# A second layer with three batches in work, unrolled: moments by bn_stats, 128-column ScalarE steps, gates as channel scalars, and the expert gate on the up rows

## The diff under test

The gate of the experts is multiplied into the up rows, once a batch, on GpSimd; x is added in the bank by a product with the identity, so the expert stage writes x itself. The second layer's weights are loaded during the experts. Its modulation is made in rows on all partitions (shift and scale of the first norm) and in columns (the others). Means and variances come from bn_stats and bn_aggr on VectorE, a tile at a time, and the norms are applied by ScalarE steps of 128 columns with a scale and a bias for each token. The gates are scalars for each channel inside the products with the scan and with r. The loop over batches is unrolled: an iteration holds the front of batch b + 1, the scan of batch b and the mixing of batch b - 1. The output leaves in halves of a batch.

```diff
+            for dst, src in later_loads:
+                sp.dma_start(dst[:], src).then_inc(x_back, 16)
+            sp.wait_ge(x_back, 16 + 16 * len(later_loads))
...
-                nc.scalar.activation(hc[:, bass.ds(2 * u, 2), :], turn_bank[:, 0:256].rearrange("p (q d) -> p q d", q=2), ACT.Copy, scale=1.0 / W_SCALE).then_inc(out_read, 1)
+                nc.scalar.activation(x2[:, bass.ds(2 * u, 2), :], turn_bank[:, 0:256].rearrange("p (q d) -> p q d", q=2), ACT.Copy).then_inc(out_read, 1)
...
+                pe.wait_ge(gated_ready, u + 1)
                 for q in range(2):
+                    nc.tensor.matmul(turn_bank[:, q * D:(q + 1) * D], ident[:], x2[:, 2 * u + q, :], start=True, stop=False)
                     for e in range(8):
-                        mm = nc.tensor.matmul(turn_bank[:, q * D:(q + 1) * D], z[:, e, q, :], up[:, e, :], start=(e == 0), stop=(e == 7))
+                        mm = nc.tensor.matmul(turn_bank[:, q * D:(q + 1) * D], z[:, e, q, :], up_gated[:, e, :], start=False, stop=(e == 7))
...
+            pe.wait_ge(x_back, 16 + 16 * len(later_loads))
...
+            def gate_up(b):
+                gate = gate0[:, bass.ds(b, 1), :].rearrange("p o d -> p (o d)")
+                nc.gpsimd.tensor_tensor(up_gated[:], up[:], spread(gate, 1, 8), ALU.mult).then_inc(gated_ready, 4)
+            gate_up(0)
+            stage(1)
+            with pool.Fori(0, B - 1) as b:
+                for i in range(4):
+                    stage(4 * b + 2 + i)
+                pool.wait_ge(out_full, 4 * b + 4)
+                gate_up(b + 1)
+            stage(PAIRS - 2)
...
+            for b in range(B):
+                for k in range(2):
+                    sp.wait_ge(x_ready, 2 * b + k + 1)
+                    sp.dma_start(out[:, some(b, k), :], x2[:, some(b, k), :]).then_inc(stored, 16)
...
+            def first_rstd(b):
+                pool.wait_ge(var1_ready, b + 1)
+                nc.gpsimd.tensor_tensor(rstd[:, 0], var[:, 0], half_neg[:, 0:TB], ALU.pow).then_inc(rstd1_ready, 1)
+            def norm_root(b):
+                pool.wait_ge(floored_ready, b + 1)
+                nc.gpsimd.tensor_tensor(r_norm[:], floored[:], half_neg[:, 0:TB], ALU.pow).then_inc(r_norm_ready, 1)
+            def second_rstd(b):
+                pool.wait_ge(var2_ready, b + 1)
+                nc.gpsimd.tensor_tensor(rstd[:, 1], var[:, 1], half_neg[:, 0:TB], ALU.pow).then_inc(rstd2_ready, 1)
+            first_rstd(0)
+            norm_root(0)
+            for b in range(B):
+                if b + 1 < B:
+                    first_rstd(b + 1)
+                    norm_root(b + 1)
+                second_rstd(b)
...
+            def modulation():
+                nc.scalar.activation(silu[:, 0], c_sb[:], ACT.Sigmoid).then_inc(sig_done, 1)
+                act.wait_ge(silu_ready, 1)
+                nc.scalar.activation(silu_rows[:], spread(silu[:, 1], 2, P), ACT.Copy).then_inc(silu_rows_ready, 1)
+            def modulation_rows():
+                for n, bank in enumerate([ring[0], ring[1], obank[0], obank[1]]):
+                    act.wait_ge(rows_full, n + 1)
+                    nc.scalar.activation(mod_rows[:, 2 * n:2 * n + 2], bank[:].rearrange("p (b j d) -> p b j d", b=2, j=2), ACT.Copy).then_inc(rows_ready, 1)
+            def normed(b):
+                act.wait_ge(shift1_ready, b + 1)
+                for t in range(TB):
+                    last = nc.scalar.activation(h[:, t], x2[:, b * TB + t], ACT.Identity, bias=shift[:, 0, t:t + 1], scale=rstd[:, 0, t:t + 1])
+                last.then_inc(normed_ready, 1)
+            def sums_of_squares(b):
+                act.wait_ge(h_ready, b + 1)
+                if b:
+                    act.wait_ge(turned, 2 * b)
+                for t in range(TB):
+                    last = nc.scalar.activation(unit[:, t], h[:, t], ACT.Square, accum_out=squares[:, t:t + 1])
+                last.then_inc(squares_ready, 1)
+            def unit_rows(b):
+                act.wait_ge(r_norm_ready, b + 1)
+                for t in range(TB):
+                    made = nc.scalar.activation(unit[:, t], h[:, t], ACT.Copy, scale=r_norm[:, t:t + 1])
+                    if t % 4 == 3:
+                        made.then_inc(unit_ready, 1)
+            def turned_units(b):
+                for k in range(2):
+                    act.wait_ge(turned, 2 * b + k + 1)
+                    nc.scalar.activation(xnT[:, half(k)], ring[k][:], ACT.Copy, scale=gamma_s[:]).then_inc(xnT_ready, 1)
+            def decays(b, k):
+                act.wait_ge(a_full, 2 * b + k + 1)
+                nc.scalar.activation(decay[:, half(k)], ring[k][:], ACT.Sigmoid).then_inc(decay_ready, 1)
+            def mix_normed(b):
+                act.wait_ge(shift2_ready, b + 1)
+                for t in range(TB):
+                    made = nc.scalar.activation(mixed[:, t], x2[:, b * TB + t], ACT.Identity, bias=shift[:, 1, t:t + 1], scale=rstd[:, 1, t:t + 1])
+                    if t % 4 == 3:
+                        made.then_inc(mixed_ready, 1)
...
+                    nc.scalar.activation(shifted[:, 1 + k * HALF:1 + (k + 1) * HALF], obank[k][:], ACT.Identity,
+                                         bias=channels(mix_shift, b), scale=channels(mix_scale, b)).then_inc(shifted_ready, 1)
...
+            def gates(b, k):
+                act.wait_ge(k_full, 2 * b + k + 1)
+                nc.scalar.activation(kact[:, half(k)], obank[0][:], ACT.Relu).then_inc(relu_ready, 1)
+                act.wait_ge(r_full, 2 * b + k + 1)
+                nc.scalar.activation(rgate[:, half(k)], obank[1][:], ACT.Sigmoid).then_inc(rgate_ready, 1)
+                act.wait_ge(relu_ready, 2 * b + k + 1)
+                nc.scalar.activation(kact[:, half(k)], kact[:, half(k)], ACT.Square).then_inc(kact_ready, 1)
+            modulation()
+            normed(0)
+            modulation_rows()
+            sums_of_squares(0)
+            unit_rows(0)
+            act.wait_ge(weights_ready, 5)
+            for b in range(B + 1):
+                scanning, mixing, ahead = b < B, b > 0, b + 1 < B
+                if scanning:
+                    turned_units(b)
+                if mixing:
+                    shifted_h(b - 1)
+                if scanning:
+                    decays(b, 0)
+                if ahead:
+                    normed(b + 1)
+                if scanning:
+                    decays(b, 1)
+                if mixing:
+                    gates(b - 1, 0)
+                if ahead:
+                    sums_of_squares(b + 1)
+                if mixing:
+                    gates(b - 1, 1)
+                if ahead:
+                    unit_rows(b + 1)
+                if scanning:
+                    mix_normed(b)
...
-            def scan(link, b):
-                for k in range(2):
-                    dve.wait_ge(decay_ready, 2 * b + k + 1)
-                    link(nc.vector.tensor_tensor_scan(scanned[:, half(k)], decay[:, half(k)], wide[1][:, half(k)], 0.0 if k == 0 else scanned[:, HALF - 1:HALF], ALU.mult, ALU.add))
-                    nc.vector.tensor_tensor(y[:, half(k)], scanned[:, half(k)], wide[0][:, half(k)], ALU.mult).then_inc(y_ready, 1)
-            def add_back(b, which, full, banks, gate, read):
-                for k in range(2):
-                    tiles = slice(4 * k, 4 * k + 4)
-                    dve.wait_ge(full, 2 * b + k + 1)
-                    nc.vector.tensor_tensor(centred[which][:, tiles, :], banks[k][:].rearrange("p (t d) -> p t d", t=4), row(gate, b)[:, tiles, :], ALU.mult).then_inc(read, 1)
-                dve.wait_ge(read, 2 * b + 2)
-                return nc.vector.tensor_tensor(tiles_of(xt, b), tiles_of(xt, b), centred[which][:], ALU.add)
...
-            with dve.Fori(1, B) as b:
-                link = Chain(dve, steps, done + (b - 1) * STEPS_SECOND)
-                centre_mix(link, b - 1)
-                dve.wait_ge(experts_added, b + 1)
-                centre(link, "scan", b)
-                variance(link, "mix", b - 1)
-                variance(link, "scan", b)
-                mix_h(b - 1)
-                scan_h(link, b)
-                unit_h(link, b)
-                gated_v(b - 1)
-                mix_out(b - 1)
-                scan(link, b)
-                scan_out(link, b)
...
+            def row(j, b):
+                return spread(mod_rows[:, b, j], 1, TB)
+            def moments_of(which, b):
+                for t in range(TB):
+                    last = nc.vector.bn_stats(moments[:, which, t], x2[:, b * TB + t])
+                link(last)
+            def variance_of(which, ready):
+                for t in range(TB):
+                    last = nc.vector.bn_aggr(mean_var[:, which, t], moments[:, which, t])
+                link(last)
+                nc.vector.tensor_scalar(var[:, which], mean_var[:, which, :, 1], LN_EPS, None, ALU.add).then_inc(ready, 1)
+            def shift_of(which):
```

(275 more changed lines are left out.)

201 lines of the change are left out of this document (38 added, 163 removed).

## The computation

```python
def modulation(c, wmod):
    mod = (silu(c) @ wmod).reshape(8, 6, 1, 128)
    sa, ca, ga, sb, cb, gb = (mod[:, i] for i in range(6))
    ga = (2 * (ga >= 0) - 1) * maximum(abs(ga), 0.25)      # gb in the same way
    return sa, ca, ga, sb, cb, gb

x = x + gb * product_key_experts(h, ...)       # end of the first layer: sum of weight * up_embed[index]

# second layer, with its own modulation
h = layernorm(x) * (1 + ca) + sa
xn = h / maximum(norm(h), 1e-12) * 128 ** 0.5 * gamma
q, kv, a = split(xn @ W_qkva.T, 3)
y_t = sigmoid(a_t) * y_(t-1) + kv_t            # a scan over the 1024 tokens of a batch
x = x + ga * (q * y)
h = layernorm(x) * (1 + cb) + sb
h_prev = h shifted by one token
r = sigmoid((mu_r * h + (1 - mu_r) * h_prev) @ W_r.T)
k = (mu_k * h + (1 - mu_k) * h_prev) @ W_k.T
x = x + gb * (r * (square(relu(k)) @ W_v.T))
```

## The kernel as it stood

| what | value |
|---|---|
| time, median of 3 runs | 3595.06 us (3592.42 to 3595.2) |
| profiled execution | 3593.08 us, span 3591.3 us, mean granted clock 0.856 |
| busy in the span | TensorE 3069.3, VectorE 2606.2, ScalarE 1313.8, GpSimd 184.3 us |
| end of the last expert copy | 3196.7 us |
| modulation of the second layer | about 3197 to 3230 us |
| first copy of the loop (L1271), batch 1 / after the loop | 3274.17 / 3560.18 us: 7 iterations of 40.9 us |
| ScalarE busy, 3274 to 3400 and 3400 to 3560 | 29.3 and 38.4 us: 9.7 us a batch |

### Profiler output for the unedited kernel

The page is one execution under the profiler, slowest core; times in us unless marked ns, Lnnn a source line. Parts: engine busy times, 40 slices in busy tenths (PEclk is TensorE's granted clock), DMA queues, the critical chain, the costliest instruction groups (busy, mean ns, idle before and its releaser), DMA issues. The chain is left out here.

```text
span 3591.3 us, 82463 instructions
## 1 busy us (share of the span) xinstructions
PE 3069.3 (85%) x32284; PEld 2455.2 (68%) x32284; DVE 2606.2 (73%) x8488; ACT 1313.8 (37%) x2231; POOL 184.3 (5%) x155
## 2 busy tenths in 40 slices
PE   5999999999999999999999568778888887763555
PEld 2888888888888888888888535555656555551222
DVE  4565766756657667566565579999999999946775
ACT  2544454454545545445454122222222222211222
POOL 0000000000000000000000000000000000002220
PEclk9999999999999999999999856766666666666777
DMA  1000000000000000000000110000000000000000
GB/s 64 1 1 7 1 1 7 1 2 7 1 7 1 1 8 1 1 7 1 7 1 1 45 48 0 0 0 0 0 0 0 0 0 0 0 10 7 12 12 18
DMA packets 6415, 25.26 MB, mean 7 GB/s; under 512 B 1360, under 2 KB 1872, under 8 KB 5840
## 3 DMA queue, kind: packets, MB, share of 16 engines
q1 hardware_dynamic: 6224, 22.57, 1.6%
HBM read 14.18 MB, written 8.39 MB: 6 GB/s over the span
## 5 line engine op out<-in xcount | busy, mean ns | idle before, releaser
L605 PEld LDWEIGHTS obank<-v_one,probs 128*128 128x128 f32 x8192 | 1069.2, 190 | 91.1 <-issue 2.6
L605 PE MATMUL obank<-v_one,probs 128*128 128x129 f32 x8192 | 1078.6, 274 | 0.0
L352 ACT ACTIVATE probs<-bank 128x512 f32<-128x512 f32 x1024 | 583.8, 597 | 746.9 <-PE bank L593 450.9
L442 DVE TENSOR_REDUCE maxes<-ring 128x1 f32<-128x512 f32 x1024 | 659.5, 686 | 129.0 <-PE ring L573 105.7
L592 PE MATMUL bank<-q_hh,k_hl 128*128 128x512 f32 x1024 | 505.2, 493 | 1.1 <-issue 0.7
L593 PE MATMUL bank<-q_lm,k_h 65*128 65x512 f32 x1024 | 406.6, 397 | 0.0
L455 DVE RECIPROCAL recip<-obank 128x1 f32<-128x1 f32 x512 | 83.4, 163 | 414.5 <-PE obank L605 401.2
L573 PE MATMUL ring<-k_hl,q_hh 128*128 128x512 f32 x1024 | 338.4, 410 | 10.4 <-DVE k_hl L434 6.0
L1054 PE MATMUL ring<-up,z 128*128 128x128 f32 x1024 | 175.7, 352 | 128.5 <-DVE parts L971 127.1
L965 DVE TENSOR_TENSOR low_hot<-ids,low_iota 128x16384 f16<-128x16384 f16 x32 | 278.1, 8692 | 9.1 <-ACT ids L865 6.0
L1054 PEld LDWEIGHTS ring<-up,z 128*128 128x128 f32 x1024 | 170.5, 265 | 140.2 <-issue 138.7
(11 more groups left out here) (220 smaller groups left out, 3499.2 us busy)
## 6 DMA issues: line engine op xcount, KB each, us to landing
xt<-in_x SPq DMA_DIRECT2D x8, 512.0 KB, 8.3
out_x<-xt SPq DMA_DIRECT2D x8, 512.0 KB, 2.6
x<-out_x SPq DMA_DIRECT2D x1, 4096.0 KB, 12.1
out_x<-x SPq DMA_DIRECT2D x8, 512.0 KB, 2.6
pk_wq<-in_w_q SPq DMA_DIRECT2D x1, 1024.0 KB, 4.9
pk_wqT<-in_w_qT SPq DMA_DIRECT2D x1, 1024.0 KB, 7.1
wmod_sb<-in_wmod SPq DMA_DIRECT2D x2, 384.0 KB
w_qk_sb<-in_w_qk SPq DMA_DIRECT2D x1, 512.0 KB, 4.3
```

Of the source, the lines that this page charges most:

```text
L352: nc.scalar.activation(probs[:, half, i, :], st[s % 4], ACT.Exp).then_inc(st_free[s % 4], 1)
L442: nc.vector.tensor_reduce(maxes[:, i, k:k + 1], ring[bank_of(at)][:], AX.X, ALU.max).then_inc(rows_maxed, 1)
L605: mm = nc.tensor.matmul(obank[j % 2][:, 0:D + 1], probs[:, half, m, cols], v_one[h % 2][:, m, :], start=(m == 0), stop=(m == TB - 1))
```

## Forecast, written ahead of the run

ScalarE was taken to set the loop's pace: 24 us, 8 x 27 us and 18 us make a tail of 258 us instead of 395, 137 us less; with 10 us more for the experts, 3470 us, range 3432 to 3512.

## Timing with the edit

Faster: a run takes 4.6% less time than it did.

The changed kernel takes 3428.29 us (median of 4 runs, 3426.31 to 3432.1) against 3595.13 us for the kernel before: a ratio of 0.9538 (95% interval 0.9521 to 0.9554), 166.8 us less.

The account below looks back on a forecast made before the run.

Parts of the forecast that it names:

- VectorE carries the chain with 30 us a batch: Second layer's loop: VectorE carries the chain, about 30 us a batch before the change and about 18 us after it.
- GpSimd's additions stretch a VectorE step to 2.04 us: Old loop: one 8-column VectorE step takes 2.04 us while GpSimd adds the experts; that addition goes away.
- Steps of 128 columns cost 0.3 us: ScalarE in the loop: 32 added steps, 0.3 us plain, 13 to 15 us beside 7.6 us of old steps.
- ScalarE therefore sets the pace: Loop after the change: ScalarE's 21 to 23 us a batch set the pace, and waits bring the period to about 27 us.
- TensorE needs 22 us or somewhat less: Loop: TensorE needs 22 us at the old mean clock of 0.76, somewhat less if denser work raises the clock.
- 24 us before the first batch's turns, 18 us for the last mixing: Ends of the tail: 24 us of modulation with the first batch's front, and 18 us for the last mixing.
- The expert stage pays 10 us: Expert stage: two more products a pair, 22 us if all exposed, counted as 10 us with GpSimd's gate multiplications.
- the tail: Modulation and batches after the experts, where the change acts after 3196 us: forecast 258 us instead of 395.
- The way in which it would have ended slower: Small ScalarE steps near 1 us each, batch at 41 us, experts paying 22 us and more: near 3610 us; slower 0.03.

## Review

### Why the kernel became faster, and by more than forecast

The main cause is the second layer, and within it two things of about the same size. The first is the order of the work: with the changed kernel's steps put back in the old order of two batches, the kernel took 3509.5 us instead of 3428.3, so having three batches in work is worth 81 us. In the old order ScalarE stood idle 8.9 us and TensorE 7.5 us an iteration for the moments and the root of the mixing's norm; with three batches in work, products of other batches fill that time. An iteration goes from 34.3 to 23.3 us with the same instructions; 1.5 us of these 11 are TensorE's own work, done at a granted clock of 0.94 instead of 0.80. The second is what the steps, the moments and the modulation save: with the expert part of the change alone the kernel took 3597.3 us, 88 us above the 3509.5. Of those 88 us the traces put 45 in the seven iterations of the loop (40.7 to 34.3 us each), 29 before the first batch's turns, the transposes with which TensorE begins a batch (54.8 to 25.4 us from the last expert copy), and about 10 in the first scan and the last mixing. The new order takes the stretch before the first turns on to 18.4 us; in the kernel before it was 60.5. How the 88 us divide among bn_stats, the ScalarE steps, the gates inside the products, the modulation, the earlier loading of the weights, the unrolled loop and the output in halves wasn't tried. The expert part by itself gives nothing: 1.001 (1.0 to 1.002).

Point by point:

- *VectorE carries the chain with 30 us a batch, and its work falls to about 18 us.* Right in direction, and 3 us too high: it fell from 30.7 to 15.1 us. Eight bn_stats steps cost 1.64 us and eight bn_aggr steps 0.64.
- *GpSimd's additions stretch a VectorE step to 2.04 us, and their removal helps.* The stretching was real, the help was not: with the additions gone the step took 0.17 us, the iteration still 40.7 us, and the wait for the v products grew from 19.3 to 42.7 us in all. The Trainium skill, SBUF — State Buffer, section "Who interferes with whom", has a VectorE step with two inputs in SBUF contend with a GpSimd instruction that reads SBUF. The trace agrees: 3024 ns with the additions and 1225 without for the step with two inputs.
- *Steps of 128 columns cost 0.3 us, and 0.1 to 0.2 more for a scale and a bias; 13 to 15 us for the 32, and 21 to 23 us for ScalarE with its old steps.* The single step was right (298, 388 and 485 ns without, with one and with two such operands). The sum was not, and this is the size of the miss: steps in a row overlap, so that eight of the longest take 3.2 us and not 3.9, the 32 take 11.3 us, and ScalarE as a whole was busy 17.8 us an iteration. The Trainium skill, ScalarE: Activation LUTs, section "What ACT_TABLE_LOAD costs", gives 186 ns + 0.833 N, 93 ns for each pointer operand and an overlap of 93 ns for steps back to back. An estimate from that page for 128 columns is 293, 386 and 479 ns for a step with none, one and two of them, and 386 ns from one of the longest to the next. The trace agrees with 298, 388 and 485 ns, and with 3.19 us for eight of the longest, which is 386 ns from one to the next.
- *ScalarE therefore sets the pace and waits bring the period to about 27 us.* This is the step that failed. The period was 22.7 us over eight batches, 35 us less in all, nearly the whole miss. The 27 us were 22 of ScalarE and 5 of waits; measured were 17.8 busy and 4.9 not busy. That the margin for waits fits is luck, for nothing had been worked out for it, and the rule that ScalarE's sum sets the pace isn't what the runs show. With 3.2 us more of the same steps placed before the second norm, where TensorE runs dry, the iteration grew by 4.0 us; with them placed where TensorE is in its run it grew by 0.7 us, and by 1.7 to 2.0 us at the same, full clock. With four of TensorE's products left out (4.0 us an iteration) it shortened by 2.2 us with ScalarE's work unchanged. At the full clock those products, 3.4 us of TensorE, were worth 1.0 us.
- *TensorE needs 22 us or somewhat less.* Right: 20.3 us at 0.94.
- *24 us before the first batch's turns, 18 us for the last mixing.* 18.4 us, and 18.1 from the last second norm to the end; the first is 6 us of the miss.
- *The expert stage pays 10 us.* It paid 11, half of the 22 us that the two more products a pair were estimated to cost if fully exposed. TensorE still waits for VectorE before these products (135 us in all); how the 11 us divide among products, gate multiplications and loads wasn't tried.

So an iteration of the changed kernel has two parts. In the first, TensorE's run and ScalarE's work are almost equally long, TensorE's the longer by 1.0 to 1.5 us. In the second stand a root, the unit rows and the second norm, 5.4 us of ScalarE that TensorE's work covers in part only. Over the whole iteration TensorE, busy 20.3 of 23.3 us, is the fuller of the two. Once it was spared the four products, it waited 2.2 us an iteration, instead of 0.4, for a Relu that stands on ScalarE behind the next batch's sums of squares; that is where the other 1.8 of the 4.0 us went.

In sum: 258 us were forecast for the tail, and it took 218 (18.4 + 181.5 + 18.1). With the experts at 11 instead of 10 us that gives 3595 - 177 + 11, the 3428 us measured within 1 us, and the difference of 42 us from the forecast. The way in which it would have ended slower, 1 us for each small ScalarE step, didn't come up.

The clock helped somewhat. TensorE's granted clock rose from 0.75 to 0.94 in the loop, a mean of its two levels of 1.2 and 2.4 GHz. In the loop before it stood idle for up to 12.5 us at a time, waiting for the tiles of the mixing (us in total, times, longest):

```profile
PE ring L1370 <- DVE l_h_mix L1277: 86.8, 7, 12.5
```

In the changed loop its longest wait in that view is 0.9 us. Its busy time fell by only 1.6 us an iteration with it, about 11 us over seven.

### What to carry to other kernels

Where no engine is full, first ask how many independent pieces are in work: the same instructions in another order gave 11 us of 34 in each iteration. Do not take an engine's sum plus a margin for the period; find the stretch in which the fullest engine stands idle, and count the other engines' steps there in full. Elsewhere they are free only up to the slack that is left, here 1.2 to 1.5 of 3.2 us. Compare iterations at the same granted clock before you call a step free: the same steps seemed to cost 0.7 us by the mean and cost 1.7 to 2.0 at equal clock. A step stretched by contention is worth its excess only if no wait behind it takes the time up, which a look at the next idle time in the trace tells.

### What the runs showed of the hardware

- A Square of 128 columns that also sums has a second instruction, 191 ns by itself. It runs within the step's own time: one pair follows the other at 0.29 us, where the Square alone is recorded with 298 ns.
- The same 3.2 us of ScalarE steps cost 4.0 us an iteration where TensorE had to stand idle for them, up to 3.96 us at a time, and the mean granted clock there fell from 0.94 to 0.87; TensorE's busy time for the same products rose from 20.3 to 21.7 us.
- The granted clock can differ between iterations with the same instructions: 0.91 to 0.93 in five of the changed kernel's six, with the first pair of products at 1.6 to 2.0 us, and 1.00 in the sixth, with 1.12 us for the pair. The iteration was 1.4 to 1.8 us shorter by it.
- A bn_stats step of 128 columns takes 279 ns, and in a row one follows the other at 0.2 us.
